# Attention scores on the 64 rows of their own group, and a reordered stretch between attention and feed-forward

### What does this kernel compute?

```python
x = x + _layernorm(_L0_attn_ref(_layernorm(x, axis=-1), Wq, Wk, Wv, Wo), axis=-1)
x = x + _layernorm(_L0_ffn_ref(_layernorm(x, axis=-1), gate_wq, gate_scale, up_wq, up_scale, down_wq, down_scale), axis=-1)
# inside the attention
logits = jnp.einsum('bhqd,bhkd->bhqk', q, k) * scale
logits = jnp.where(causal[None, None], logits, jnp.finfo(logits.dtype).min)
out = jnp.einsum('bhqk,bhkd->bhqd', jax.nn.softmax(logits, axis=-1), v)
# inside the feed-forward
h = jax.nn.silu(gate) * up
```

### What was edited?

The S and ST products read only the 64 rows of their own group, of both qT and kT. The zeros in qT and their semaphore go. TensorE gets two filler products ahead of the transposes of the attended rows (B 1), two between them and the next ones (AX), and two between those and the output projection (WO). On ScalarE the load of the SILU table comes after the copy AX instead of ahead of it. The row `y_mid` (projection minus its mean) is made by ScalarE from a negated mean in place of VectorE, and VectorE does the two small steps of the flag before Y1 instead of after it.

```diff
-    pe += [("B", 1), ("AX",), ("WO",)]
-    act += looks[5:7] + [("OC", 1), ("SILU",), ("AX",)] + looks[7:] + [("XU",)]
+    pe += [("WARM", 2, TURNED[0]), ("B", 1), ("WARM", 2, TURNED[0]), ("AX",), ("WARM", 2, TURNED[0]), ("WO",)]
+    act += looks[5:7] + [("OC", 1), ("AX",), ("SILU",)] + looks[7:] + [("Y_MID",), ("XU",)]
...
-    dve += [("MOST",), ("Y1_STATS",), ("Y_MID",), ("Y1",), ("TURNED",), ("FLAG",), ("XU",), ("X2_STATS",), ("X2",)]
+    dve += [("MOST",), ("Y1_STATS",), ("TURNED",), ("FLAG",), ("Y1",), ("XU",), ("X2_STATS",), ("X2",)]
...
-            nc.gpsimd.memset(qT[rows_of(0), 1::2].bitcast(F32), 0.0).then_inc(zeros_ready, 1)
...
+                elif kind == "Y_MID":
+                    act.wait_ge(neg_ready, 1)
+                    nc.scalar.activation(y_mid[:], bank[3][:], ACT.Identity, bias=neg_mean[:, 0:1]).then_inc(y_mid_ready, 1)
...
+            def negated_mean(slot):
+                dve.wait_ge(mean_ready, slot + 1)
+                nc.vector.tensor_scalar(neg_mean[:, slot - ATT:slot - ATT + 1], mv[:, slot, 0:1], -1.0, None, ALU.mult).then_inc(neg_ready, 1)
...
-            nc.vector.memset(qT[rows_of(1), 0::2].bitcast(F32), 0.0).then_inc(zeros_ready, 1)
...
-                elif kind == "Y_MID":
-
-                    dve.wait_ge(mean_ready, ATT + 1)
-                    nc.vector.tensor_scalar(y_mid[:], bank[3], mv[:, ATT, 0:1], None, ALU.subtract).then_inc(y_mid_ready, 1)
+                    negated_mean(ATT)
...
-                    pe.wait_ge(zeros_ready, 2)
...
-                            op = mm(score[k % 2][:, col + a:col + z], qT[:, g, P * qb:P * (qb + 1)], kT[:, g // 2, a:z], True, True)
+                            op = mm(score[k % 2][:, col + a:col + z], qT[rows_of(g % 2), g, P * qb:P * (qb + 1)], kT[rows_of(g % 2), g // 2, a:z], True, True)
...
-                            mm(o[:, col:col + QW * (HB - first)], kT[:, g // 2, P * j:P * (j + 1)], qT[:, g, QW * first:HB * QW], n == 0, False)
+                            mm(o[:, col:col + QW * (HB - first)], kT[rows_of(g % 2), g // 2, P * j:P * (j + 1)], qT[rows_of(g % 2), g, QW * first:HB * QW], n == 0, False)
```

More of the change, by code:

```diff
@@ L276, in decoder_layer @@
         expo = sb("expo", [P, 1])
-        neg_mean = sb("neg_mean", [P, 1])
+        neg_mean = sb("neg_mean", [P, 3])
         rowmax = sb("rowmax", [P, NKV, QB])
@@ L375, in decoder_layer @@
         qmul_ready, qrot_ready, qhi_ready, qlo_ready, qt_done = sem("qmul_ready"), sem("qrot_ready"), sem("qhi_ready"), sem("qlo_ready"), sem("qt_done")
-        q_act_ready, q_dve_ready, zeros_ready = sem("q_act_ready"), sem("q_dve_ready"), sem("zeros_ready")
+        q_act_ready, q_dve_ready = sem("q_act_ready"), sem("q_dve_ready")
         s_done, max_ready, mhi_ready, mlo_ready = sem("s_done"), sem("max_ready"), sem("mhi_ready"), sem("mlo_ready")
@@ L731, in _ @@
             hidden_high(3)
-            act.wait_ge(neg_ready, 1)
-            nc.scalar.activation(y_sb[:], y_sb[:], ACT.Identity, bias=neg_mean[:, 0:1]).then_inc(centred_ready, 1)
+            act.wait_ge(neg_ready, 2)
+            nc.scalar.activation(y_sb[:], y_sb[:], ACT.Identity, bias=neg_mean[:, FIN - ATT:FIN - ATT + 1]).then_inc(centred_ready, 1)
         @block.vector
@@ L971, in _ @@
             dve.wait_ge(mean_ready, FIN + 1)
-            nc.vector.tensor_scalar(neg_mean[:], mv[:, FIN, 0:1], -1.0, None, ALU.mult).then_inc(neg_ready, 1)
+            negated_mean(FIN)
             dve.wait_ge(centred_ready, 1)
```

### What does the profiler show before the change?

One profiled execution on the slowest core, in us unless ns is written; L12 is line 12 of the kernel. 1 busy time (PEld: TensorE's weight loads), 2 busy tenths in 40 slices (PEclk: granted clock), 3 DMA queues, 4 the chain that ended last, 5 costly groups with the idle time before them and its releaser, 6 DMA issues.

```text
span 114.0 us, 1860 instructions; the slowest of 8 cores (112.6 to 114.0 us)
## 1 busy us (share of the span) xinstructions
PE 100.6 (88%) x604; PEld 71.4 (63%) x604; DVE 80.9 (71%) x191; ACT 60.4 (53%) x116; POOL 33.0 (29%) x68
## 2 busy tenths in 40 slices
PE   6989999999987799999999989968996999999900
PEld 2458883879853388776556765535744888898600
DVE  5017738987899889999988969988187245647362
ACT  5000224678978488898688997889001213223120
POOL 7900605885570266555404000000010300000010
PEclk9999999999999999999999999997699999999997
DMA  3699999999999999999999600000000000000002
GB/s 110 163 283 316 300 290 313 324 374 352 313 326 329 296 332 335 310 277 287 352 342 362 227 30 0 6 0 0 0 0 3 0 0 6 0 0 0 6 0 92
DMA packets 5194, 20.11 MB, mean 176 GB/s; under 512 B 832, under 2 KB 1600, under 8 KB 4288
## 3 DMA queue, kind: packets, MB, share of 16 engines
q0 software_dynamic: 720, 11.01, 29.8%
q1 hardware_dynamic: 4464, 8.97, 25.4%
HBM read 19.72 MB, written 0.26 MB: 175 GB/s over the span
## 4 chain that ended last, share of the span: by engine, by line
PE 56%; ACT 10%; DMA 10%; SPq 9%; issue 6%; DVE 4%; POOL 1%; DVEq 0%; ACTq 0%
PE bank L984 35%; PE score L984 18%; DMA xT<-x_t 10%; SPq L493 9%; PE score L1000 2%; ACT prob L687 2%; ACT kT L656 1%; DVE stats L739 1%; ACT L695 1%; PE bank L1000 1%; ACT qT L674 1%; ACT qT L679 1%; ACT v_sb L650 1%; ACT k_st L663 1%; DVE y_mid L850 1%
## 5 line engine op out<-in xcount | busy, mean ns | idle before, releaser
L807 DVE CUSTOM_DVE_ANT_0 score<-score,mask_sb 128x512 f32<-128x512 f32 (+3 forms) x32 | 25.6, 854 | 2.6 <-PE score L984 2.6
L687 ACT ACTIVATE prob<-bank 128x512 f32<-128x512 f32 (+2 forms) x40 | 20.4, 560 | 5.1 <-PE bank L984 3.9
L555 POOL TENSOR_TENSOR rstd<-mv,expo 128x1 f32<-128x1 f32 x12 | 6.9, 572 | 52.5 <-DVE mv L746 52.5
L984 PE MATMUL bank<-qT,kT 128*128 128x512 f32 (+3 forms) x64 | 16.9, 332 | 1.2 <-ACT prob L687 0.3
L984 PE MATMUL score<-kT,qT 128*128 128x512 f32 (+1 forms) x48 | 15.2, 400 | 1.0 <-ACT kT L656 0.7
L984 PE MATMUL bank<-wkv,xT 128*128 128x256 f32 x64 | 15.1, 383 | 0.8 <-DVE wkv L768 0.6
L984 PEld LDWEIGHTS bank<-qT,kT 128*128 128x128 f32 x64 | 10.6, 188 | 6.3 <-ACT prob L687 2.9
L984 PEld LDWEIGHTS bank<-wkv,xT 128*128 128x128 f32 x64 | 11.7, 190 | 2.8 <-issue 1.0
L701 ACT ACTIVATE looked<-w_gu_first 128x1024 bf16<-128x1024 f32 x9 | 9.5, 1055 | 0.4 <-DMA w_gu_first<-ffn_gu 0.3
L984 PE MATMUL bank<-no_data 128*128 128x512 bf16 x25 | 8.5, 482 | 1.1 <-POOL no_data L566 1.1
L984 PE MATMUL bank<-prob,v_sb 128*32 128x448 f32 (+7 forms) x128 | 9.2, 411 | 0.0
(11 more groups left out here) (128 smaller groups left out, 181.0 us busy)
## 6 DMA issues: line engine op xcount, KB each, us to landing
w_gu_first<-ffn_gu POOLq DMA_DIRECT2D x3, 2048.0 KB, 19.3
w_down<-ffn_down POOLq DMA_DIRECT2D x1, 3584.0 KB, 34.7
xT<-x_t SPq DMA_DIRECT2D x8, 256.0 KB, 9.3
x_sb<-x SPq DMA_DIRECT2D x8, 256.0 KB, 11.5
wq_raw<-w_q SPq DMA_DIRECT2D x1, 1024.0 KB, 9.8
wo_raw<-wo SPq DMA_DIRECT2D x1, 1024.0 KB, 10.3
w_gu_last<-ffn_gu POOLq DMA_DIRECT2D x1, 1024.0 KB, 23.7
gate_sc<-gate_scale SPq DMA_DIRECT2D x1, 896.0 KB, 21.3
```

The lines of the kernel that those rows point to most:

```text
L555: nc.gpsimd.tensor_tensor(rstd[:, slot:slot + 1], mv[:, slot, 1:2], expo[:], ALU.pow).then_inc(rstd_ready, 1)
L687: nc.scalar.activation(prob[:, g % CG, PROB_AT[b]:PROB_AT[b + 1]], bank[SHIFTED[turn % 3]][:, ST_FIRST[b]:ST_FIRST[b] + ST_WIDTH[b]], ACT. ...
L807: op = nc.vector.tensor_tensor_reduce(sc, sc, mask_sb[:, S - width:S], 1.0, -3 * BIG, ALU.add, ALU.max, rowmax[:, g, qb:qb + 1])
L984: return nc.tensor.matmul(o, l, r, start=start, stop=stop)
```

### What were the times without the change?

| what | value |
|---|---|
| time, median of 3 runs | 116.21 us (115.94 to 116.46) |
| the profiled execution: time, span of its slowest core | 115.84 us, 114.0 us |
| spans of the 8 cores | 112.6 to 114.0 us |
| PE, DVE, ACT, POOL busy over the span | 88%, 71%, 53%, 29% |
| PE, DVE, ACT busy in 43.00 to 46.50 us (3.50 us, one group of attention) | 3.41, 3.29, 3.17 us |
| PE clock on core 7, 78.00 to 87.00 us, and in the stretches on either side | 0.81, and 1.00 |
| chain that ended last: PE, ACT, DMA, SPq | 56%, 10%, 10%, 9% |
| feed-forward's first product, core 7 | starts at 87.19 us |

### What did the forecast say?

In attention TensorE, VectorE and ScalarE are all over 90% busy, with the chain of waits on TensorE. Terms of 0, minus 1.2, plus 0.5, plus 0.2 and minus 0.3 sum to minus 0.8 us: 115.4 us, range 114.2 to 119.5.

### Did it help?

Slower: a run takes 26.6% more time than it did.

The kernel is slower by over a quarter: 149.31 us (147.01 to 152.54, 5 runs) against 116.14 us (115.91 to 116.46), at a ratio of 1.266 (95% interval 1.259 to 1.273). The ratio is taken only over executions in which neither half of the chip lagged at a lower clock, of which the changed kernel had two, 147.01 and 147.37 us. The profiled execution took 147.01 us, the span of its slowest core 145.2 us, and all eight cores are long, 135.5 to 145.2 us, where they spanned 112.6 to 114.0.

What follows compares the result with a forecast made beforehand.

Steps and rivals of the forecast that it cites:

- I give this part nothing: Attention's score products: halving the rows takes away no column, so the forecast gain is nothing.
- The stated way to the other side: Attention: 64-row products between 128-row ones may stop TensorE at each switch, 7 us partly hidden, near 120 us; slower: 0.36.
- The stretch behind the attention: Output projection up to the branch's read: fillers, table load, y_mid and earlier flag, summing to minus 0.8 us.
- The fillers: TensorE's idle time before the output projection: six fillers should hold the clock, minus 1.2 us for the slowest core.
- The wait for the last looks at the weights: Before the statistics: moved table load pushes the last two looks past the projection's end, plus 0.5 us.
- y_mid on ScalarE: Behind the projection: about as long as VectorE's 0.75 us, with negated mean and handover ahead, plus 0.2 us.
- The early flag: Ahead of the branch: the earlier flag lets it be read earlier, minus 0.3 us.

### Why was the prediction wrong?

**The main cause.** The score products on 64 rows left TensorE at 1.2 GHz for most of the attention. With the 64 rows alone put into the kernel before, the time is 149.4 us; with everything of the change but the 64 rows it is 115.9. On the slowest core of the changed kernel the clock was 0.50 from 36 to 95 us, and a group of attention took 7.0 us in place of 3.46. Two parts were told apart. Changes between 64 and 128 rows, ten a group, cost 5.1 us: with the small mask products on 64 rows between score products on 128, the kernel took 121.0 us at clock 1.00 through the attention. The other 28.3 us (26.2 by the mean of the two quickest executions, 147.2 us) come with the rows of the score products, and nearly all of that is the clock: at full clock, with the same ten changes, a group took 4.20 us with the score products on 64 rows and 4.15 with them on 128.

**"I give this part nothing."** This step, the term for the halved rows put at 0 us, failed. It was argued from columns, and for the columns it was right: on a core that kept its clock, with the mask products on 64 rows too, a group took 3.45 us against 3.46 before. But it took two things as given that the profile before had shown only for products on 128 rows: that the clock stays at 2.4 GHz while TensorE is busy, and that a weight load hides behind the product ahead of it. In its place the runs show 5.1 us for the changes of rows and 26 to 28 us with the rows themselves.

**The stated way to the other side.** It named the stop at each change of rows, ten a group, about 7 us less what waits hide. That was the right mechanism for one part of the loss and nearly its size: 5.1 us measured, 0.7 us a group at full clock. It reached only 120 us, because it left the clock at 1.00. The missing step was the fall of the clock under products that use half of the rows, and a range that ended at 119.5 us did not cover even its own rival.

**The stretch behind the attention.** Forecast minus 0.8 us; with it alone the kernel is 0.6% faster, about 0.65 us. The fillers held the clock as said: on core 7, the slowest in the profile before, the output projection's products start 0.23 us apart in place of 0.42, and from the first to the statistics of the row it takes 1.27 us less, the waits included. The wait for the last looks at the weights was forecast at 0.5 us; the statistics start at 81.94 us and the projection ends at about 81.6 (four products at 0.23 us behind the one of 80.27, plus the last one's way out), so some 0.35 us are lost. Without that wait the fillers gave some 1.6 us on this core, where 1.2 were forecast. The kernel gained less than the core, as only three of eight cores (0, 5 and 7) had a lower clock there before, 0.57 to 0.61 over 78 to 82 us. y_mid on ScalarE was forecast at plus 0.2 us and cost 0.11 (1.93 against 1.82 us from the statistics to x2). The early flag was forecast at minus 0.3 us and gave 0.44 (2.05 against 2.49 us from x2 to the feed-forward). In the changed kernel all this is buried under the loss.

**How the two parts of the loss act on each other.** Four kernels with the same reordered stretch make a table:

| score products | mask products | changes a group | clock in attention | us |
|---|---|---|---|---|
| 128 rows | 128 rows | none | 1.00 | 115.93 |
| 128 rows | 64 rows | 10 | 1.00 | 121.0 |
| 64 rows | 64 rows | 2 | 1.00 up to 66 us, or 0.50 from about 37 us; differs by core | 139.94 |
| 64 rows | 128 rows | 10 | 0.50 from 46 us at the latest; back for some us on four cores | 149.31 |

Gaps alone do not lower the clock. 64 rows with two changes a group leave it to chance: 22 of 32 core spans stayed under 121 us, 10 were above 131, and the slowest core sets the time. 64 rows with ten changes lowered it on all eight cores by 46 us. The two parts do not simply add: taken the other way round, the rows cost 24.0 us (139.94 - 115.93) and the eight further changes a group 9.4 (149.31 - 139.94). A lost clock mostly stayed lost while the work was on 64 rows. On four of the eight cores of the changed kernel (0, 1, 3 and 6) it came back between 75 and 80 us, late in or right behind group 4, and was down again by 86 us; the other four stayed at 0.50. (Group 4 has the first products with the values, on 128 rows, between its score products; the rest stand from the end of group 7 on, and groups 5 and 6 have none.) That products on 64 rows do less for the clock than products on 128 is also shown without attention: with the ten filler products at the kernel's start on 64 rows, the eight products behind them took 3.10 to 3.78 us over the cores in place of 1.89 to 2.68. Why the rows matter is not shown.

**What stays open.** With score and mask products both on 64 rows, one core of eight lost the clock at about 37 us and seven kept it up to 66; what decides that was not found. Nor is it shown that the 128-row products of group 4 brought the clock back on four cores: a kernel with 128-row fillers inside the groups was not tried.

### What carries over to other kernels?

Padding the score products with zeros up to 128 rows cost no time here (3.46 us a group against 3.45 on 64 rows), and it kept both the clock and the hidden weight loads: before taking such a padding away, ask what is gained by it. Read the granted clock of a stretch as a thing that the kernel earns with the kind of its products: ask of a change what it does to that before summing durations. Where a stage mixes kinds of products, count the changes of rows and price each from a trace; here each took about 0.1 us, of which 0.064 us (5.1 us over 80) were left in the kernel's time.

### What did the runs show of the hardware?

- Ten dense 64-row filler products of zeros do not raise the clock; the same ten on 128 rows do (the next eight products take 3.78 against 1.89 us on one core, 3.10 to 3.78 against 1.89 to 2.68 over all eight).
- At full clock 64-row products run at the rate of 128-row ones (a group 3.45 against 3.46 us). The Trainium skill, "TensorE: Matmul & The Clock Gate", in its table of advice, says the same of a single product on 32 rows: as long as on 128. The trace agrees for 64.
- A change between 64-row and 128-row products costs about 0.1 us each way at full clock (0.32 against 0.23 us to the mask product, 0.16 against 0.05 from it to the next), and the weight load starts only with its product; between 96 and 128 rows there is no such gap (0.04 us from the mask product to the next).
- With score and mask products on 64 rows, the fall to half clock differs from core to core and from run to run of the same kernel: core spans of 115.2 to 120.3 or 131.5 to 139.0 us, and nothing between, over four executions.
